# Attention over routed slots: smaller projection and output pieces, the routed score tiles in pairs, and one of three scalings on ScalarE

## The chip, the cores and the metric

The kernel runs on one core of one Trainium2 chip. The metric is the device time of one execution in microseconds (us). All data go in and come out once per execution. The engines are TensorE (PE in the profile; PEld are its weight loads), VectorE (DVE), ScalarE (ACT), GpSimd (POOL) and SyncE (SP), which issues nearly all DMAs. Each runs its own queue in order, and they wait for each other through semaphores.

## What is computed

A block of a transformer on x of 8 batches x 512 rows x 256 columns, with 8 heads of width 32 (values 64): a layer norm with modulation, an attention whose keys and queries go through routed expansions, a residual add, a second norm, a ternary-quantized matmul and a second residual add. Cut to the attention:

```python
logits = jnp.einsum('hbtd,dn->hbtn', q, Wgate)          # 4 routed expansions per head
w, idx = jax.lax.top_k(softmax(logits), 2)              # the row takes 2 of them, and 2 shared ones
rw = ...                                                # weights of the 6 expansions, 0 where not taken
qe = (q @ Wq_exp) * mask;  ke = (k @ Wk_exp) * mask     # R = 6 expansions
attn = softmax(einsum('rbqhd,rbkhd->rbhqk', qe, ke) / D ** 0.5)
o = einsum('rbqhd,rbqh->bqhd', einsum('rbhqk,rbkhd->rbqhd', attn, ve), rw)
o = (o * silu(g)).reshape(b, t, 512) @ Wo
x = x + ga * o;  h = layernorm(x) * (1 + cb) + sb
x = x + gb * (ternary_quantize(h) @ w_rram.T)
```

## The kernel before

The kernel gives each query row four slots: two shared expansions, and its first and second routed one. The order of all work is written out by hand in Python. For each batch `i` there are 8 heads `w`, and for each head 8 steps `j`; every engine's block walks through the same `(w, j)`. A batch thus has 64 score tiles. Step `j` is the tile of query block `t = j // 2` (128 rows) and kind `routed = j % 2`; a tile is two slots x 512 keys, two PSUM banks. `scores` holds three such tiles (`RING`).

For a tile TensorE makes two 128x512 score matmuls and, if it is routed, two more with four rows of masks (`rules`), which lie in two of the array's four row groups (`rule_rows`, by `w % 2`). It waits for `exp_done` of the tile three before (L1312). VectorE takes the negated maximum of each row (`nmax`, L1036). ScalarE makes the two exponentials with their sums (L776), and after the last tile of the head `ez` (L782). At step 1 of the next head VectorE works out `coef`, a factor for each row and slot (L952 to L956). GpSimd then scales slots 0, 1 and 2 of each of the four query blocks in place (`scale_slots`, L570), and VectorE adds slot 3, times its factor, to slot 0 (`mix`, L961) at the steps in `ADDS`, waiting for `scaled`.

Beside the tiles stand smaller products, by the table `BESIDE`: at `(w, j)` TensorE makes the listed items behind the step's score matmuls, into one of two PSUM banks in turn, and it first waits until the item two places before has been taken out of its bank (`bank_before`, `taken`). ScalarE takes hT, h2T, q, k, v, oT and AT, ahead of the same step's exponentials; VectorE takes qx (behind a ScalarE copy `stage`, L749), g (behind a tanh on ScalarE), lg, un, PV, ao and ff, behind the same step's maximum and mix. The items: AT is the sum and transposition of slots 0 to 2 of one query block (12 matmuls), four per head; qx are the expanded queries of a coming head; PV the product with the values of two heads; g, v, q, k, ao, ff the projections. `PV` is 512 rows wide, `v` is 384 columns wide for each query block, with a further item `vl` for the last 128 columns, and `ao` takes two query blocks.

VectorE also computes the statistics of both norms (`statistics`, L875 to L885), the routing in pairs of small operations over twelve steps from (4, 4) on, and the ternary values. GpSimd multiplies the queries with masks (`mask_queries`, L584), takes the square roots (`root`), and adds the residuals. SyncE's queue holds `load_keys`, `load_rules` and `load_queries` of each coming head: per head 8 query, 2 key, 2 rule, 1 `q4` and 2 mask DMAs. Ahead of the batches there is a prologue ("pre"), and behind them a tail.

## Time and profile before

| | us |
|---|---|
| median of 3 runs | 1381.46 (1379.86 to 1389.88) |
| the profiled execution, its own time | 1379.99 |
| its span in the profile, first to last instruction | 1378.2 |
| mean granted TensorE clock | 0.961 |

The span leaves 1.8 us of the execution's own time outside. In the rows below times are in us from the span's start, means in ns. "x2" counts instructions of one kind that follow each other; a row's length runs from the start of its first to the end of its last, and as matmuls are pipelined, the time that a group takes from TensorE is the distance to the next row's start. What stands behind "idle before" or in square brackets is how long the engine stood idle ahead of it and what ended that. An fp32 matmul is recorded as two instructions.

### The profile page before, as it was taken

The page shows a single profiled execution, that of the slowest core. Times are in us where ns is not written, and L with a number is a line of the kernel's source. Part 1 is how long each engine was busy: PE and PEld are TensorE (multiplying, and loading weights), DVE is VectorE, ACT ScalarE, POOL GpSimd, SP SyncE. Part 2 cuts the span into 40 slices and gives each one's busy share as a digit, 9 for nine tenths or more (in the row PEclk, how much of TensorE's full clock was granted, in tenths as well). Part 3 has the DMA queues.
Part 4 walks back from the last instruction along what each step waited for, and adds up shares of the span by engine and source line. Part 5 has one row for each costly group of instructions (what it writes and reads, how often), then busy time and mean ns, then how long its engine had stood idle before and what let it go on. Part 6 is the DMA issues. An engine that isn't in the chain of part 4 may idle for free.

```text
span 1378.2 us, 21682 instructions
## 1 busy us (share of the span) xinstructions
PE 1246.9 (90%) x7040; PEld 791.6 (57%) x7040; DVE 1131.8 (82%) x1745; ACT 992.6 (72%) x2648; POOL 826.4 (60%) x989
## 2 busy tenths in 40 slices
PE   7479989998999899999999989898999989998986
PEld 5136555755656555665656556575566655565564
DVE  3478889779997899879997799978898789978973
ACT  2178787777787687777877777886778777777871
POOL 0256565574875567566756649657576766666650
PEclk9579999999999999999999999999999999999998
DMA  6444334342543426343353335434254433533210
GB/s 184 110 125 122 105 91 128 98 110 80 142 113 94 111 66 169 83 119 101 85 147 97 95 94 143 107 84 122 69 141 115 98 85 89 149 104 92 64 39 16
DMA packets 100671, 144.26 MB, mean 105 GB/s; under 512 B 13128, under 2 KB 48328, under 8 KB 100560
## 3 DMA queue, kind: packets, MB, share of 16 engines
q1 hardware_dynamic: 100224, 142.34, 39.2%
q8 instruction: 57, 0.93, 0.3%
q10 hardware_dynamic: 336, 0.54, 0.2%
q14 instruction: 54, 0.44, 0.1%
HBM read 49.75 MB, written 9.19 MB: 43 GB/s over the span
## 4 chain that ended last, share of the span: by engine, by line
PE 54%; DVE 28%; ACT 7%; POOL 5%; issue 2%; DMA 2%; SPq 1%; POOLq 0%; ACTq 0%; DVEq 0%
PE aux L1124 40%; PE scores L1124 14%; DVE nmax L1036 12%; ACT probs L776 5%; DVE probs L961 3%; POOL probs L570 3%; POOL q4m L584 2%; DVE stats L875 1%; DVE gT L1056 1%; DMA M<-mask_rows 1%; DVE stage L1076 1%; DVE gT L1061 1%; DVE mv L880 1%; ACT AT L653 1%; DVE eq L945 1%
## 5 line engine op out<-in xcount | busy, mean ns | idle before, releaser
L776 ACT ACTIVATE probs<-scores,nmax 128x512 f32<-128x512 f32 x1024 | 695.5, 692 | 186.0 <-DVE nmax L1036 184.4
L570 POOL TENSOR_SCALAR probs<-probs,coef 128x512 f32<-128x512 f32 x762 | 565.8, 762 | 420.1 <-DVE coef L956 420.1
L1036 DVE TENSOR_REDUCE nmax<-scores 128x2 f32<-128x1024 f32 x512 | 619.9, 1218 | 59.8 <-PE scores L1124 56.5
L1124 PE MATMUL aux<-ident,probs 128*128 128x128 f32 x3072 | 396.6, 280 | 23.3 <-ACT AT L653 23.3
L1124 PE MATMUL scores<-keys,queries 128*128 128x512 f32 x1024 | 390.4, 471 | 17.5 <-ACT probs L776 16.6
L1124 PEld LDWEIGHTS aux<-ident,probs 128*128 128x128 f32 x3072 | 343.6, 143 | 77.4 <-issue 35.9
L1124 PEld LDWEIGHTS scores<-keys,queries 128*128 128x128 f32 x1024 | 171.5, 195 | 151.8 <-issue 80.9
L961 DVE SCALAR_TENSOR_TENSOR probs<-probs,coef 128x512 f32<-128x512 f32 x256 | 235.3, 920 | 0.9 <-ACT probs L681 0.9
L776 ACT ACTIVATION_READ_ACCUMULATOR probs<-scores,nmax 128x1 f32 x1024 | 215.7, 211 | 0.0
L584 POOL TENSOR_TENSOR q4m<-q,M 128x512 f32<-128x512 f32 x128 | 165.2, 1310 | 48.4 <-DMA M<-mask_rows 37.1
L653 ACT ACTIVATE AT<-aux 128x512 f32<-128x512 f32 x256 | 153.8, 601 | 48.6 <-PE aux L1124 44.8
L1124 PE MATMUL aux<-AT,v 128*64 128x512 f32 x512 | 116.9, 598 | 0.8 <-ACT AT L653 0.8
L1124 PE MATMUL scores<-rules 4*128 4x512 bf16 x512 | 100.5, 389 | 0.0
L1124 PE MATMUL aux<-q,foldS 128*32 128x512 f32 x256 | 70.3, 628 | 30.5 <-POOL q4m L584 30.1
L1076 DVE TENSOR_TENSOR stage<-aux,stage 128x512 fp32r<-128x512 f32 x64 | 44.2, 691 | 61.0 <-ACT stage L749 60.6
L1124 PEld LDWEIGHTS scores<-rules 4*128 4x128 bf16 x512 | 24.1, 91 | 95.0 <-issue 95.0
L1124 PE MATMUL aux<-Wv,hT 128*128 128x384 f32 (+1 forms) x256 | 64.4, 389 | 8.9 <-ACT v L653 8.9
L1124 PE MATMUL aux<-q4m,foldR 128*32 128x512 f32 x256 | 70.3, 629 | 0.0
L1124 PEld LDWEIGHTS aux<-AT,v 128*64 128x64 f32 x512 | 34.1, 136 | 62.7 <-issue 60.1
L749 ACT ACTIVATE stage<-aux 128x512 fp32r<-128x512 f32 x64 | 39.0, 609 | 42.6 <-PE aux L1124 32.1
L1124 PE MATMUL aux<-hT,Wg 128*128 128x512 f32 x128 | 61.8, 605 | 3.8 <-DVE stage L1076 3.8
L1124 PE MATMUL aux<-hT,Wq 128*128 128x512 f32 x64 | 39.9, 760 | 14.4 <-ACT AT L653 14.4
(140 smaller groups left out, 970.7 us busy)
## 6 DMA issues: line engine op xcount, KB each, us to landing
queries<-stage SPq DMA_DIRECT2D x508, 128.0 KB, 2.7
q<-q_rows SPq DMA_DIRECT2D x64, 256.0 KB
M<-mask_rows SPq DMA_DIRECT2D x128, 128.0 KB
keys<-kT SPq DMA_DIRECT2D x128, 128.0 KB, 2.6
xn<-x SPq DMA_DIRECT2D x8, 512.0 KB, 4.2
q_rows<-qT SPq DMA_DIRECT2D x8, 512.0 KB, 3.5
xs<-x SPq DMA_DIRECT2D x8, 512.0 KB, 9.1
out<-xh SPq DMA_DIRECT2D x7, 512.0 KB, 8.5
```

Source lines behind the costliest of these rows:

```text
L570: last = nc.gpsimd.tensor_scalar(e, e, coef[:, h % 2, t, s:s + 1], 1.0, ALU.mult, ALU.mult)
L584: nc.gpsimd.tensor_tensor(q4m[:, n, :], q4[:, a, :], M[:, a, n, :], ALU.mult).then_inc(q_masked, 1)
L653: return nc.scalar.activation(dst, src, func, **kw).then_inc(act_took, 1)
L749: nc.scalar.activation(stage[:, 0, :], bank(kind, item)[:], ACT.Copy).then_inc(high_ready, 1)
L776: e = nc.scalar.activation(probs[:, w % 2, t, s, :], tile[:, n, :], ACT.Exp, bias=nmax[:, w % 2, t, s:s + 1], accum_out=den[:, w % 2, t, s ...
L875: n = mark(nc.vector.bn_stats(stats[:, t, :], rows[:, t, :]))
L880: nc.vector.tensor_tensor(odd, stats[:, part, 1], stats[:, part, 4], ALU.subtract)
L945: link(nc.vector.tensor_tensor(by_tile(eq[:]), by_tile(oh), masked, ALU.mult))
L961: return nc.vector.scalar_tensor_tensor(acc, probs[:, h % 2, t, SUMS, :], coef[:, h % 2, t, SUMS:SLOTS], acc, ALU.mult, ALU.add)
L1036: nc.vector.tensor_reduce(nmax[:, w % 2, t, s0:s0 + 2], tile[:], X, ALU.max, negate=True).then_inc(nmax_ready, 1)
L1076: nc.vector.tensor_tensor(stage[:, 1, :], bank(kind, item)[:], stage[:, 0, :].bitcast(F32), ALU.subtract).then_inc(dve_took, 1)
L1124: return nc.tensor.matmul(out_, lhs, rhs, start=start, stop=stop, **kw)
```

## The change

- The order of a head's tiles becomes that of `TILE_AT`: unrouted 0, unrouted 1, routed 0, routed 1, unrouted 2, unrouted 3, routed 2, routed 3. TensorE issues the two routed tiles of a pair together at step 2 (and 6): four score matmuls, then four rule matmuls in four row groups, and one signal for both tiles. It first waits for the exponentials of the tile just before the last one. At steps 3 and 7 it has no tiles, only items.
- Items of steps 2 and 6 are taken out at steps 3 and 7 (`LATER`).
- `v` is now four items of 128 columns, `PV` two halves of 256 rows for each two heads, `ao` one item for each query block. Statistics and the ternary step are in halves; the closing part of the statistics (`moments`) is a step of its own. Many items stand at other steps: qx at step 3 behind an AT, k 1 and the values in later heads, `normalise` at (1, 0).
- ScalarE scales slot 2 of each query block of the head before (`third_scaled`) at steps 2, 4, 5 and 6, behind that step's exponentials; GpSimd scales slots 0 and 1. AT waits for both.
- The rules of a head are loaded by four DMAs, with its keys, into two buffers; before, two DMAs and four buffers.

```diff
 STEPS = 2 * QT
 QG = H * R * D // P
-FIRST_STATISTICS, FIRST_NORM, SECOND_STATISTICS = (0, 4), (1, 6), (3, 5)
-LOGIT_EXP, ROUTING, ROUTING_STEPS, TERNARY, COUNTS = (4, 3), (4, 4), 12, (6, 1), (7, 6)
+FIRST_STATISTICS, FIRST_MOMENTS, FIRST_NORM = ((0, 0), (0, 2)), (0, 4), (1, 0)
+SECOND_STATISTICS, SECOND_MOMENTS = ((3, 4), (3, 6)), (4, 0)
+LOGIT_EXP, ROUTING, ROUTING_STEPS, TERNARY, COUNTS = (4, 4), (4, 4), 12, ((6, 0), (6, 2)), (7, 7)
 PREPARES = ((2,), (3,), (4,), (5,), (6,), (7,), (H,), (H + 1,))
 DEPTH = 4
 TURN, SIDES, FOLD, FOLD_TAKEN, GATES = (3, 2), (3, 2), (4, 4), (4, 4), (4, 5)
 ADDS = {3: 0, 5: 1, 6: 2, 7: 3}
 SUMS = SLOTS - 1
+SCALES = {2: 0, 4: 1, 5: 2, 6: 3}
+TILE_AT = ((0, 0), (1, 0), (0, 1), (1, 1), (2, 0), (3, 0), (2, 1), (3, 1))
 TILES = H * STEPS
 RING = 3
-V1 = (H - 2) * DV
 KINDS = {
     "pre": (False, False, True), "first": (True, False, True), "mid": (True, True, True),
...
 BESIDE = {
-    (0, 0): [("AT", 6, 1, -1)], (0, 1): [("AT", 6, 2, -1)], (0, 2): [("qx", 2, 0)], (0, 3): [("AT", 6, 3, -1), ("g", 3, -1)],
-    (0, 4): [("v", 0, 0)], (0, 5): [("v", 1, 0)], (0, 6): [("v", 2, 0)], (0, 7): [("AT", 7, 0, -1), ("v", 3, 0)],
...
+    (0, 0): [("AT", 6, 1, -1)], (0, 1): [("AT", 6, 2, -1)], (0, 3): [("AT", 6, 3, -1), ("qx", 2, 0)], (0, 4): [("k", 1, 0)],
+    (0, 5): [("v", 0, 0)], (0, 6): [("AT", 7, 0, -1)], (0, 7): [("g", 3, -1)],
+    (1, 0): [("AT", 7, 1, -1)], (1, 1): [("AT", 7, 2, -1)], (1, 2): [("hT", 0, 1)], (1, 3): [("AT", 7, 3, -1), ("qx", 3, 0)],
+    (1, 4): [("PV", 3, 0, -1)], (1, 5): [("PV", 3, 1, -1)], (1, 6): [("AT", 0, 0, 0), ("hT", 1, 1)], (1, 7): [("ao", 0, -1)],
+    (2, 0): [("AT", 0, 1, 0)], (2, 1): [("AT", 0, 2, 0)], (2, 2): [("q", 0, 1)], (2, 3): [("AT", 0, 3, 0), ("qx", 4, 0)],
+    (2, 4): [("ao", 1, -1)], (2, 5): [("ao", 2, -1)], (2, 6): [("AT", 1, 0, 0)], (2, 7): [("ao", 3, -1)],
+    (3, 0): [("AT", 1, 1, 0)], (3, 1): [("AT", 1, 2, 0)], (3, 2): [("g", 0, 0)], (3, 3): [("AT", 1, 3, 0), ("qx", 5, 0)],
+    (3, 4): [("PV", 0, 0, 0)], (3, 5): [("PV", 0, 1, 0)], (3, 6): [("AT", 2, 0, 0)], (3, 7): [("q", 1, 1)],
+    (4, 0): [("AT", 2, 1, 0)], (4, 1): [("AT", 2, 2, 0)], (4, 2): [("lg", 1)], (4, 3): [("AT", 2, 3, 0), ("qx", 6, 0)],
+    (4, 4): [("g", 1, 0)], (4, 5): [("v", 1, 0)], (4, 6): [("AT", 3, 0, 0)],
+    (5, 0): [("AT", 3, 1, 0)], (5, 1): [("AT", 3, 2, 0)], (5, 2): [("h2T", 0, -1)], (5, 3): [("AT", 3, 3, 0), ("qx", 7, 0)],
+    (5, 4): [("PV", 1, 0, 0)], (5, 5): [("PV", 1, 1, 0)], (5, 6): [("AT", 4, 0, 0), ("h2T", 1, -1)], (5, 7): [("v", 2, 0)],
+    (6, 0): [("AT", 4, 1, 0), ("oT", 1)], (6, 1): [("AT", 4, 2, 0)], (6, 2): [("v", 3, 0)], (6, 3): [("AT", 4, 3, 0)],
+    (6, 4): [("k", 0, 1)], (6, 5): [("ff", 0, -1)], (6, 6): [("AT", 5, 0, 0)], (6, 7): [("ff", 1, -1), ("qx", 0, 1)],
+    (7, 0): [("AT", 5, 1, 0)], (7, 1): [("AT", 5, 2, 0)], (7, 2): [("g", 2, 0)], (7, 3): [("AT", 5, 3, 0), ("qx", 1, 1)],
+    (7, 4): [("PV", 2, 0, 0)], (7, 5): [("PV", 2, 1, 0)], (7, 6): [("AT", 6, 0, 0), ("un", 1)],
 }
+LATER = {2: 3, 6: 7}
 FRONT = {
     (3, 0): [("hT", 0, 1), ("hT", 1, 1)], (3, 4): [("q", 0, 1), ("q", 1, 1)], (4, 3): [("lg", 1)],
-    (5, 0): [("k", 0, 1), ("k", 1, 1)], (6, 0): [("oT", 1)], (6, 6): [("qx", 0, 1)], (7, 2): [("qx", 1, 1)],
+    (5, 0): [("k", 0, 1)], (6, 0): [("oT", 1)], (6, 6): [("qx", 0, 1)], (7, 2): [("qx", 1, 1)],
     (7, 4): [("un", 1)],
...
             def load_rules(b, h):
-                for n in range(S):
-                    sp.dma_start(rules[rule_rows(h % 2, n), h % DEPTH // 2, :, :],
-                                 mask_rows[bass.ds(b, 1), 3 * NE * h:3 * NE * (h + 1)].rearrange(
-                                     "b (k e) t -> (b e) k t", e=NE)[:, n::2 - n, :]).then_inc(rules_loaded[h % DEPTH], 16)
+                for u in range(2):
+                    for n in range(S):
+                        sp.dma_start(rules[rule_rows(u, n), h % 2, :, :],
+                                     mask_rows[bass.ds(b, 1), 3 * NE * h:3 * NE * (h + 1)].rearrange(
+                                         "b (k e) t -> (b e) k t", e=NE)[:, n::2 - n, :]).then_inc(rules_loaded[h % 2], 16)
...
-                        taken(sp, i, kind, ("ao", 1, -1))
+                        taken(sp, i, kind, ("ao", QT - 1, -1))
                         load_gate(i - 1, 1)
                     rel, h = divmod(w + 1, H)
                     if scores_ if rel == 0 else after and kind != "pre":
                         scores_are_past(rel, h - 2)
-                        if rel == 1:
-                            sp.wait_ge(k_low, (i + 1) * KC + KC)
+                        sp.wait_ge(k_low, (i + rel) * KC + (h // HG + 1))
                         load_keys(h)
+                        load_rules(i + rel, h)
...
                         if w < H - 2:
                             if k == 0:
                                 mask_queries(rel, h)
+                    if scores_ and (w, k) == (1, 0):
+                        low_of_k(1)
                     if after:
-                        if (w, k) == (1, 0):
+                        if (w, k) == (0, QT):
                             root(i + 1, 0)
-                        if (w, k) == (6, 3):
+                        if kind == "pre" and (w, k) == (5, QT):
+                            low_of_k(0)
+                        if (w, k) == (6, QT):
                             mask_queries(1, 0)
-                        if (w, k) == ((5, QT) if kind == "pre" else (6, QT)):
-                            low_of_k(0)
-                            low_of_k(1)
+                            if kind != "pre":
+                                low_of_k(0)
                         if (w, k) == (7, 0):
                             mask_queries(1, 1)
...
+                            for t in range(HALF * (k - 2), HALF * (k - 1)):
+                                last = nc.gpsimd.tensor_scalar(xh[:, t, :], xs[:, t, :], rstd[:, 1, t:t + 1],
+                                                               nbias[:, 1, t:t + 1], ALU.mult, ALU.add)
...
-                            elif name == "vl":
-                                take(item, v[:, :, V1:H * DV], src=bank(kind, item)[:].rearrange("p (t c) -> p t c", t=QT))
+                                take(item, v[:, :, P * n:P * (n + 1)], src=bank(kind, item)[:].rearrange(
+                                    "p (t c) -> p t c", t=QT))
                             elif name == "g":
                                 aux_is_full(act, i, kind, item)
                                 nc.scalar.activation(gT[:, n, :], bank(kind, item)[:], ACT.Tanh,
                         if after and (w, j) == FIRST_NORM:
                             normalise(i + 1)
                         if scores_:
-                            t, routed = j // 2, j % 2
+                            t, routed = TILE_AT[j]
                             m = i * TILES + w * STEPS + j
                             tile = scores[m % RING]
                             act.wait_ge(nmax_ready, m + 1)
                                     bias=nmax[:, w % 2, t, s:s + 1],
                                     accum_out=den[:, w % 2, t, s:s + 1])
                             e.then_inc(exp_done, 1)
+                        rel, h = mixing(w - 1)
+                        if j in SCALES and (scores_ if rel == 0 else before and kind != "tail"):
+                            act.wait_ge(coef_ready, (i + rel) * H + (h + 1))
+                            third = probs[:, h % 2, SCALES[j], SUMS - 1, :]
+                            nc.scalar.activation(third, third, ACT.Copy, scale=coef[:, h % 2, SCALES[j], SUMS - 1:SUMS]
+                                                 ).then_inc(third_scaled, 1)
+                        if scores_:
                             if j == STEPS - 1:
...
                         for kc in range(KC):
                             last = mm(ps[:], weight[:, kc, P * n:P * (n + 1)], hT[:, b % 2, kc, :], kc == 0, kc == KC - 1)
                     elif name == "v":
-                        for kc in range(KC):
-                            last = mm(ps[:, 0:V1], hT[:, b % 2, kc, P * n:P * (n + 1)], Wv[:, kc, 0:V1], kc == 0, kc == KC - 1)
-                    elif name == "vl":
                         for t in range(QT):
                             for kc in range(KC):
-                                last = mm(ps[:, P * t:P * (t + 1)], hT[:, b % 2, kc, P * t:P * (t + 1)], Wv[:, kc, V1:H * DV],
-                                          kc == 0, kc == KC - 1)
+                                last = mm(ps[:, P * t:P * (t + 1)], hT[:, b % 2, kc, P * t:P * (t + 1)],
...
                     elif name == "AT":
                         t = item[2]
                         pe.wait_ge(mixed, b * (H * QT) + (n * QT + t + 1))
+                        if (b, n) != (NB - 1, H - 1):
+                            pe.wait_ge(third_scaled, b * (H * QT) + (n * QT + t + 1))
                         for k in range(QT):
                             for s in range(SUMS):
                                 last = mm(ps[:, P * k:P * (k + 1)], probs[:, n % 2, t, s, P * k:P * (k + 1)],
                                           ident[:], s == 0, s == SUMS - 1, is_transpose=True)
                     elif name == "PV":
-                        taken(pe, i, kind, ("AT", 2 * n + 1, QT - 1, item[-1]))
+                        first = item[2] * (QT // 2)
+                        taken(pe, i, kind, ("AT", 2 * n + 1, first + QT // 2 - 1, item[-1]))
+                        cols = slice(P * first, P * (first + QT // 2))
                         for k in range(QT):
                             for a in range(2):
                                 h = 2 * n + a
-                                last = mm(ps[DV * a:DV * (a + 1), :], v[:, k, DV * h:DV * (h + 1)],
-                                          AT[:, a, k, :], k == 0, k == QT - 1)
+                                last = mm(ps[DV * a:DV * (a + 1), 0:HID], v[:, k, DV * h:DV * (h + 1)],
+                                          AT[:, a, k, cols], k == 0, k == QT - 1)
                     elif name == "ao":
-                        taken(pe, i, kind, ("PV", VC - 1, -1))
-                        for r in range(2):
-                            t = 2 * n + r
-                            for m in range(VC):
-                                last = mm(ps[:, r * HID:(r + 1) * HID], gT[:, m, P * t:P * (t + 1)], Wo[:, m, :],
-                                          m == 0, m == VC - 1)
+                        taken(pe, i, kind, ("PV", VC - 1, n // 2, -1))
+                        for m in range(VC):
+                            last = mm(ps[:, 0:HID], gT[:, m, P * n:P * (n + 1)], Wo[:, m, :], m == 0, m == VC - 1)
                     elif name == "ff":
-                        pe.wait_ge(xq_ready, b + 1)
+                        pe.wait_ge(xq_ready, KC * b + KC)
                         for r in range(2):
...
                         if kind == "tail" and (w, j) == (2, 0):
                             finish()
                         if scores_:
-                            t, routed = j // 2, j % 2
+                            t, routed = TILE_AT[j]
                             m = i * TILES + w * STEPS + j
                             a = w % 2
-                            q = slice(P * t, P * (t + 1))
+                            tiles = [(m, t), (m + 1, t + 1)][:0 if routed and t % 2 else 1 + routed]
                             if j == 0:
                                 pe.wait_ge(keys_loaded[a], loads(i, w, KEYS))
                                 pe.wait_ge(queries_loaded[w % DEPTH], loads(i, w, QUERIES, DEPTH))
-                            if j == 1:
-
-                                pe.wait_ge(rules_loaded[w % DEPTH], loads(i, w, RULES, DEPTH))
-
-                            if m >= RING:
-                                pe.wait_ge(exp_done, m - RING + 1)
-                            tile = scores[m % RING]
-                            for n in range(2):
-                                last = mm(tile[:, n, :], queries[:, w % DEPTH, S * routed + n, q],
-                                          keys[:, a, :],
-                                          True, not routed)
+                            if j == 2:
+
+                                pe.wait_ge(rules_loaded[a], loads(i, w, RULES))
+
+                            for k, u in tiles:
+                                if k >= RING:
+                                    pe.wait_ge(exp_done, k - RING + 1)
+                                for n in range(2):
+                                    last = mm(scores[k % RING][:, n, :],
+                                              queries[:, w % DEPTH, S * routed + n, P * u:P * (u + 1)], keys[:, a, :],
+                                              True, not routed)
                             if routed:
-                                for n in range(2):
-                                    group = rule_rows(a, n)
-                                    last = mm(tile[:, n, :], rules[group, w % DEPTH // 2, 0, q],
-                                              rules[group, w % DEPTH // 2, 1, :], False, True)
-                            last.then_inc(scores_full, 1)
+                                for k, u in tiles:
+                                    for n in range(2):
+                                        group = rule_rows(u % 2, n)
+                                        last = mm(scores[k % RING][:, n, :], rules[group, a, 0, P * u:P * (u + 1)],
+                                                  rules[group, a, 1, :], False, True)
+                            if tiles:
```

## Rows read from the trace of the kernel before

**Rows 1.** The page: busy time (share of the span) and instructions of each engine.
```profile
PE 1246.9 (90%) x7040; PEld 791.6 (57%) x7040; DVE 1131.8 (82%) x1745; ACT 992.6 (72%) x2648; POOL 826.4 (60%) x989
```
**Rows 2.** Busy time in one middle batch (columns as in the row's head).
```profile
core 0: us, PE busy (x) PEld busy (x) DVE busy (x) ACT busy (x) POOL busy (x), PEclk, DMA share, GB/s
562.62:722.24 159.62, 148.95 (x862) 94.56 (x861) 139.18 (x214) 122.68 (x330) 104.73 (x124) 1.00 0.42 109
```
**Rows 3.** The residual add, once a batch: first and last start of seven.
```profile
L607 POOL TENSOR_TENSOR xs<-xs,xh x7: 2371/2376/2382, 279.3 to 1249.4; 128x1024 f32<-128x1024 f32 x7
```
**Rows 4.** VectorE's timeline at `coef`, once a head: head 5 lies between these.
```profile
643.29 0.17 DVE L952 SCALAR_TENSOR_TENSOR coef<-ez,NM 128x16 f32<-128x16 f32 x1
...
662.55 0.17 DVE L952 SCALAR_TENSOR_TENSOR coef<-ez,NM 128x16 f32<-128x16 f32 x1
```
**Rows 5.** TensorE's timeline (start us, length us), one stretch of head 1.
```profile
562.65 0.71 PE L1124 MATMUL scores<-keys,queries 128*128 128x512 f32 x2
563.29 0.62 PE L1124 MATMUL aux<-q,foldS 128*32 128x512 f32 x2
...
564.28 0.73 PE L1124 MATMUL scores<-keys,queries 128*128 128x512 f32 x2
564.95 0.39 PE L1124 MATMUL scores<-rules 4*128 4x512 bf16 x2
565.27 1.53 PE L1124 MATMUL aux<-ident,probs 128*128 128x128 f32 x12
566.56 1.17 PE L1124 MATMUL scores<-keys,queries 128*128 128x512 f32 x4
567.66 0.39 PE L1124 MATMUL scores<-rules 4*128 4x512 bf16 x2
567.98 3.65 PE L1124 MATMUL aux<-AT,v 128*64 128x512 f32 x16
```
**Rows 6.** The same timeline in head 2: a 128-column piece of `v`.
```profile
590.54 2.05 PE L1124 MATMUL aux<-Wv,hT 128*128 128x128 f32 x16
592.35 0.71 PE L1124 MATMUL scores<-keys,queries 128*128 128x512 f32 x2
```
**Rows 7.** VectorE's timeline in head 1: a maximum, and two of the four mixes.
```profile
565.99 1.22 DVE L1036 TENSOR_REDUCE nmax<-scores 128x2 f32<-128x1024 f32 x1
567.13 1.03 DVE L961 SCALAR_TENSOR_TENSOR probs<-probs,coef 128x512 f32<-128x512 f32 x1
...
575.28 0.74 DVE L961 SCALAR_TENSOR_TENSOR probs<-probs,coef 128x512 f32<-128x512 f32 x1
```
**Rows 8.** ScalarE's timeline: a copy, an exponential pair, `normalise`, the six tail scales.
```profile
562.93 0.60 ACT L653 ACTIVATE AT<-aux 128x512 f32<-128x512 f32 x1 [0.22 <-PE aux L1124]
563.42 0.68 ACT L776 ACTIVATE probs<-scores,nmax 128x512 f32<-128x512 f32 x1
...
564.75 0.60 ACT L749 ACTIVATE stage<-aux 128x512 fp32r<-128x512 f32 x1
...
571.99 2.08 ACT L665 ACTIVATE xn<-xn,nbias,rstd 128x256 f32<-128x256 f32 x4
...
1339.27 3.77 ACT L681 ACTIVATE probs<-probs,coef 128x512 f32<-128x512 f32 x6
```
**Rows 9.** Groups by line over the whole run (busy us, mean ns | idle before).
```profile
L570 POOL TENSOR_SCALAR probs<-probs,coef 128x512 f32<-128x512 f32 x762 | 565.8, 762 | 420.1 <-DVE coef L956 420.1
L961 DVE SCALAR_TENSOR_TENSOR probs<-probs,coef 128x512 f32<-128x512 f32 x256 | 235.3, 920 | 0.9 <-ACT probs L681 0.9
L880 DVE TENSOR_TENSOR mv<-stats 128x4 f32<-128x4 f32 x15 | 13.6, 907 | 0.0
```
**Rows 10.** TensorE's timeline at a longer wait, late in the run.
```profile
1307.05 0.73 PE L1124 MATMUL scores<-keys,queries 128*128 128x512 f32 x2 [2.22 <-ACT probs L776]
```
**Rows 11.** The stretch behind that wait (columns as in rows 2).
```profile
1307.10:1313.00 5.90, 5.90 (x19) 3.88 (x20) 4.89 (x7) 4.40 (x13) 5.37 (x7) 0.71 0.00 0
```
**Rows 12.** The query loads of that batch in SyncE's queue: ns min/median/max.
```profile
L375 SPq DMA_DIRECT2D queries<-stage x64: 557/600/1597, 566.1 to 709.5; - x64
```

107 lines of the change are left out of this document (58 added, 49 removed), and 14 rows, old and new, of the table BESIDE.

## The prediction

> **What bounds the kernel now.** I read the page first: TensorE is busy for 90% of the span, VectorE 82%, ScalarE 72%, GpSimd 60% [rows 1]. The table by stretches says more: in a middle batch of 159.6 us TensorE is busy for 149.0, VectorE for 139.2, ScalarE for 122.7, GpSimd for 104.7, at full granted clock [rows 2]. Six batches follow each other at (1249.4 - 279.3) / 6 = 161.7 us [rows 3], 20.2 per head. So TensorE's own work is some 18.6 per head, and 1.3 to 1.6 per head is waiting. The timelines show where: a light head is TensorE's work without a gap, while in head 5 (643.3 to 662.6, 19.3 us) VectorE has no idle time, because the routing stands there [rows 4]. Two engines thus bound the kernel in turn, and ScalarE has 37 us of air in a batch. What keeps them apart is the ring: a tile's scores wait only for the exponentials three tiles back.
>
> **What TensorE saves.** A single unrouted tile costs 562.65 to 563.29 = 0.64, a routed one 564.28 to 565.27 = 0.99, of which the two rule matmuls 0.32, side by side in two row groups. Four score matmuls in a row cost 566.56 to 567.66 = 1.10, an AT 1.28 (565.27 to 566.56), a qx 0.99 (563.29 to 564.28) [rows 5]. A pair of routed tiles costs 1.98 before. After, it costs 1.10 plus the rules. The rule matmuls lie between 0.32 (all four side by side, as two are now) and 0.64 (two after two); I take 0.32, because each has a row group of its own, as the two have now. So 1.42 for a pair, 0.56 less; two pairs per head, less the 0.2 that neighbouring tiles without an item between them save already: 0.9 per head, 7 per batch. The Trainium skill (TensorE: Matmul & The Clock Gate, Part 3) gives four packed row tiles as 3.07 times as fast, not 4; by that four rule matmuls of 0.39 would last some 0.51, an estimate that adds 0.12 per pair and 15 us to the run; the 0.39 of two side by side [rows 5] neither confirms nor refutes it.
>
> **What the smaller pieces cost.** Sixteen records of 128 columns take 590.54 to 592.35 = 1.81 [rows 6], 0.113 each; sixteen of 512 in `PV` last 3.65 [rows 5], so a half takes about 1.8. The work is the same; at most each of the dozen more items per batch costs the 0.1 between groups, 9 us in the run, at least nothing. I take 0.3 per batch, inside the sizes used below (1.8 for a large item). More rule DMAs: two more per head at 0.6 [rows 12], all in SyncE's queue ahead of the `q4`, mask and query loads. They delay these by 1.2; the queries are needed a head later. Nothing, as long as that holds; without this cover 1.2 per head.
>
> **What ScalarE gains as work.** Six such scalings in the tail take 3.77, 0.63 each [rows 8]. The 252 new ones (63 heads x 4) are 159 us, 20 per batch: from 122.7 to 143 busy of 161. From below a copy out of PSUM bounds it, 562.93 to 563.42 = 0.49. I take 0.63, the same instruction. GpSimd loses 252 of 762 scalings [rows 9]; it is not the bound. VectorE's mixes show what is gained: 1.03 while GpSimd scales, 0.74 when it is done [rows 7], 0.92 in the mean; the four-element `mv` operations last 0.91 in the mean [rows 9]. A third of GpSimd's scaling gone gives VectorE at most a third of 256 x 0.18 = 46, 15 us, that is 0.25 per head.
>
> **The new order, by durations.** Call the start of a head's first routed pair zero.
> - First half. The pair's last rule matmul ends at 1.10 + 0.39 = 1.5; its maximum takes 1.22 [rows 7] to 2.75; the exponentials 563.42 to 564.75 = 1.33 [rows 8] to 4.1; then the new scaling to 4.7; only then is the item of step 2 taken, by `LATER`, to 5.3. TensorE has made that item and the AT of step 3 by 1.42 + 1.7 + 1.28 = 4.4, and qx, which needs the bank of the step-2 item, waits 0.9. Then qx 0.99, a tile 0.64, an item 1.8, a tile 0.64, an item 1.8: the second pair starts at 11.2. (ScalarE's own chain, qx stage, two tiles and a take, would allow 10.3.)
> - Second half, counted anew: 4.7 as above; AT 0.49 to 5.2; the item of step 7 to 5.7; exponentials to 7.0; `ez`, AT to 7.6; exponentials of the next head's first tile to 9.1. The next pair's second tile waits for these, its first does not (0.5 earlier), so it counts as 8.6. TensorE itself gets its bank back at 4.7 + 0.6 = 5.3, and two ATs and a tile (1.28 + 0.64 + 1.28) end at 8.5. So 8.6.
> - Sum 19.8 per head, 158.4 per batch. The heads differ: g at step 2 is freed by VectorE behind a tanh, +0.7 in heads 3 and 7; head 0 has nothing at step 2, -1.7; `normalise` (2.0 [rows 8]) now stands between the AT and the exponentials of (1, 0), +2.0; hT, h2T and `es` +1.1; ff with qx at (6, 7) +1.2; heads 4 and 7 without a ScalarE item at step 7, -1.0 together; rounding +0.1. Together 161.5.
> - VectorE's lumps come on top. The routing fills head 5 already [rows 4], and VectorE now also waits for the pair and for the late qx, about 1 each per head: +2.5 over heads 4 and 5. Counts, first moments and ternary +1.5. The first is a judgement from the timeline; the second comes from the `mv` operations held for 0.91 in the mean, which GpSimd's work beside them causes, and from the like in the counts. This is 165.5.
>
> The pairing gives TensorE 7 us per batch; the waits for the bank (0.9), for the next AT's bank (0.9) and for the exponentials take them back. What is late next is the maximum of the following tile, and behind it ScalarE.
>
> **The sum.** 165.5 - 161.7 = 3.8 per batch. Six middle batches, and the first and last at 0.8 as they lack items: 7.6 x 3.8 = 29. In front of the first batch one k product less, -2; in the tail the first half of PV is multiplied during the second, -1. From the profiled execution's 1380.0: 1406. The median of the runs shown lies 1.5 above it: 1407.
>
> **Rivals.**
> - *TensorE stays the bound* (faster). The waits for banks are covered since ScalarE runs ahead; then a batch loses 7 and what remains idle stays, 161.7 - 7 = 154.7, 1380 - 53 = 1327; with half of it 1353. For it: light heads are TensorE work alone, and the worst lumps (PV, statistics) become smaller. Against: the bank wait is in the code's order, behind one exponential and one scaling. It decides when TensorE's waiting grows by less than 0.9 per head, which is one of the two bank waits.
> - *Level.* Gains and waits cancel, VectorE's lumps vanish with its smaller share of contention: 161.5 per batch, 1376; up to 1395.
> - *Much slower.* Either the rules run two after two, +0.32 x 128 = 41, to 1448, or TensorE's waits become so long that its clock falls: behind an idle time of 2.22 us [rows 10] the granted clock is 0.71 over the next 5.9 us [rows 11], which loses 0.29 x 5.9 = 1.7. At such a fall in two heads of five (26 of 64) it costs 44, to 1451. Against: in the middle batch the clock stays 1.00 [rows 2], and the waits I find are 0.9 to 1.6.
> - *The scaling is the whole loss.* The same 1407, but without the two scalings on the chain (2 x 0.63 x 64 = 81) the rest of the change would give 1326. This concerns the cause, not the time, and has no chance of its own.
>
> The Trainium skill (TensorEngine Tiling (Array Packing), PSUM Bottleneck) warns that behind packed matmuls the evacuation of PSUM may become the bottleneck. The trace's idle time is with ScalarE now (37 us in the batch, [rows 2]), and this change spends 20 of it on another task.
>
> **Chances.** Forecast (1394 to 1430) 0.36; level 0.26; faster 0.26; much slower 0.12. About 1% is what a measurement of this kernel can tell from no change. So faster by over 1% 0.26, within 0.26, slower 0.48. The range leaves out half of the faster case and some of the slowest: 1350 to 1452. It takes in the cheaper scaling (0.49, twice per head on the chain: -18), the dearer rules (+41) and no lumps (-30). The forecast's own range is 1390 to 1430.
>
> **What would show it.** Right: TensorE waits in every head for a ScalarE take ahead of qx and ahead of the AT at (w+1, 0), 0.5 to 1 each; ScalarE busy 88% or more in a batch; heads of about 20 us with little spread; rules x4 in 0.39; GpSimd's scaling down by a third; mix under 0.9. Wrong: batches under 160 with TensorE busy over 93%; rules in 0.7; a mean clock under 0.95; VectorE's idle time larger behind ScalarE's `stage` than 1 per head.

## The result, and the profile after

The changed kernel takes 1498.61 us (median of 4, 1497.59 to 1506.54); the kernel before took 1380.66 beside it. The ratio is 1.086, 95% interval 1.079 to 1.093: slower by 118 us, where 26 were forecast. The profiled execution's span is 1495.8 us, with a mean granted TensorE clock of 0.929.

The page's busy times, to be read beside [rows 1]:

```profile
PE 1276.8 (85%) x7808; PEld 863.6 (58%) x7808; DVE 1112.0 (74%) x1791; ACT 1143.3 (76%) x2892; POOL 617.0 (41%) x737
```

One middle batch, and the first and last of seven residual adds, as in [rows 2] and [rows 3]:

```profile
583.43:761.40 177.97, 154.69 (x954) 104.85 (x953) 137.12 (x220) 142.20 (x360) 78.44 (x92) 0.95 0.37 98
...
L620 POOL TENSOR_TENSOR xs<-xs,xh x7: 2361/2369/2371, 296.8 to 1358.4; 128x1024 f32<-128x1024 f32 x7
```

A batch lasts (1358.4 - 296.8) / 6 = 176.9 us in place of 161.7. ScalarE has the 20 us more that were worked out, GpSimd a quarter less, VectorE 2 less. TensorE, which should have 7 less to do, is busy for 5.7 more, and 23 us are idle, where 10.7 were. The granted clock (behind the five busy times) is 0.95 in this batch in place of 1.00, so some of its matmuls last longer; `e12_pieces_alone` below shows that the new pieces add busy time too. The groups by line (busy, mean ns | idle before) for the rules, the new scaling and the mix, to be read beside [rows 9]:

```profile
L1154 PE MATMUL scores<-rules 4*128 4x512 bf16 x512 | 51.1, 390 | 0.0
L798 ACT ACTIVATE probs<-probs,coef 128x512 f32<-128x512 f32 x252 | 182.1, 723 | 0.0
L985 DVE SCALAR_TENSOR_TENSOR probs<-probs,coef 128x512 f32<-128x512 f32 x256 | 226.9, 886 | 3.1 <-POOL probs L580 2.8 <-ACT probs L695 0.3
```

TensorE's longest waits over the whole run (us in total, times, longest):

```profile
PE aux L1154 <- ACT AT L667: 59.5, 66, 2.5
PE scores L1154 <- ACT probs L789: 52.3, 41, 2.6
PE aux L1154 <- DVE gT L1087: 29.2, 16, 2.4
...
PE aux L1154 <- ACT h2T L667: 11.6, 7, 2.2
PE aux L1154 <- DVE unmasked L1096: 9.9, 7, 1.8
```

These are waits for a bank (`aux`) to be taken out, and for exponentials (`scores`). (Three dots stand for lines left out, here and below.) TensorE's timeline in head 1 shows each of them once:

```profile
607.27 0.73 PE L1154 MATMUL scores<-keys,queries 128*128 128x512 f32 x2 [1.94 <-ACT probs L789]
607.94 0.40 PE L1154 MATMUL scores<-rules 4*128 4x512 bf16 x4
...
612.42 0.62 PE L1154 MATMUL aux<-q,foldS 128*32 128x512 f32 x2 [2.19 <-ACT hT L667]
...
613.42 1.22 PE L1154 MATMUL scores<-keys,queries 128*128 128x512 f32 x2
614.57 3.04 PE L1154 MATMUL aux<-AT,v 128*64 128x256 f32 x16
...
618.21 1.95 PE L1154 MATMUL aux<-AT,v 128*64 128x256 f32 x16
...
621.21 0.39 PE L1154 MATMUL scores<-rules 4*128 4x512 bf16 x4
...
625.52 1.99 PE L1154 MATMUL aux<-Wo,gT 128*128 128x256 f32 x8 [2.01 <-ACT AT L667]
...
631.99 0.40 PE L1154 MATMUL scores<-rules 4*128 4x512 bf16 x4
```

```profile
603.74 2.15 ACT L679 ACTIVATE xn<-xn,nbias,rstd 128x256 f32<-128x256 f32 x4
...
613.40:617.50 4.10, 4.10 (x22) 2.07 (x18) 1.82 (x2) 3.33 (x10) 2.28 (x2) 0.58 0.26 54
```

The first wait is for the exponentials that `normalise` (2.15 on ScalarE) delays. The second, ahead of qx, is for the item of step 2, which is taken at step 3; behind it the granted clock is down, 0.58 over 4.1 us (two score matmuls need 1.15 where 0.64 is usual, the first half of PV 3.04 where the second needs 1.95). The third is for the AT of step 6, which is taken at step 7, ahead of the third item of steps 6 and 7. From first pair to second pair it is 13.3 us, and 10.8 to the next head's.

### The profile page after: what moved, and what is told of

It is laid out like the page before. It is cut to its first block and busy times, and to the rows that moved or that the text cites. A ratio compares the mean times of both kernels' runs of the same rounds, so it can differ in the third digit from the quotient of the medians.

```text
span 1495.8 us, 23492 instructions
## 1 busy us (share of the span) xinstructions
PE 1276.8 (85%) x7808; PEld 863.6 (58%) x7808; DVE 1112.0 (74%) x1791; ACT 1143.3 (76%) x2892; POOL 617.0 (41%) x737
## 5 line engine op out<-in xcount | busy, mean ns | idle before, releaser
L580 POOL TENSOR_SCALAR probs<-probs,coef 128x512 f32<-128x512 f32 x510 | 374.4, 757 | 667.2 <-DVE coef L980 667.2
L1154 PEld LDWEIGHTS aux<-ident,probs 128*128 128x128 f32 x3072 | 364.0, 147 | 89.6 <-ACT AT L667 35.0
L594 POOL TENSOR_TENSOR q4m<-q,M 128x512 f32<-128x512 f32 x128 | 147.9, 1178 | 126.5 <-DMA M<-mask_rows 70.0
L798 ACT ACTIVATE probs<-probs,coef 128x512 f32<-128x512 f32 x252 | 182.1, 723 | 0.0
L1154 PE MATMUL aux<-q,foldS 128*32 128x512 f32 x256 | 83.5, 737 | 75.4 <-DVE gT L1087 27.2
L1154 PE MATMUL aux<-AT,v 128*64 128x256 f32 x1024 | 132.0, 403 | 4.4 <-ACT AT L667 2.3
L1154 PEld LDWEIGHTS aux<-AT,v 128*64 128x64 f32 x1024 | 71.3, 144 | 62.4 <-issue 22.4
L1154 PE MATMUL aux<-Wv,hT 128*128 128x128 f32 x512 | 71.1, 298 | 16.3 <-ACT AT L667 16.3
L1154 PEld LDWEIGHTS aux<-Wv,hT 128*128 128x128 f32 x512 | 67.6, 210 | 21.1 <-ACT AT L667 17.9
L1154 PE MATMUL aux<-Wo,gT 128*128 128x256 f32 x224 | 56.2, 396 | 12.8 <-ACT AT L667 12.8
L1154 PEld LDWEIGHTS aux<-q,foldS 128*32 128x32 f32 x256 | 10.1, 116 | 94.4 <-DVE gT L1087 30.7
```

The costliest lines, as they stand in the source:

```text
L580: last = nc.gpsimd.tensor_scalar(e, e, coef[:, h % 2, t, s:s + 1], 1.0, ALU.mult, ALU.mult)
L594: nc.gpsimd.tensor_tensor(q4m[:, n, :], q4[:, a, :], M[:, a, n, :], ALU.mult).then_inc(q_masked, 1)
L798: nc.scalar.activation(third, third, ACT.Copy, scale=coef[:, h % 2, SCALES[j], SUMS - 1:SUMS]).then_inc(third_scaled, 1)
L1154: return nc.tensor.matmul(out_, lhs, rhs, start=start, stop=stop, **kw)
```

## The experiments

**First group: undo one part of the change.** `e1_third_back`: GpSimd scales all three slots.

```diff
-SCALES = {2: 0, 4: 1, 5: 2, 6: 3}
+SCALES = {}
...
-                def scale_slots(rel, h, t, n=SUMS - 1):
+                def scale_slots(rel, h, t, n=SUMS):
...
```

> The changed kernel with GpSimd scaling all three slots again; the pairing, the later takes and the small pieces stay. Theory S (the scaling on ScalarE stands ahead of the take that frees a bank, in both halves of a head, 2 x 0.63 us x 64 = 81 us, and its waits let TensorE's clock fall): 1498 - 81 = 1417 or less, as clock falls vanish with it; with those 30 to 50 us more, about 1380. Theory P (the paired signal and the takes one step later are the loss, the scaling only fills ScalarE's idle time): within 15 us of 1498. Theory G (VectorE held by GpSimd's work): slower than 1498, since GpSimd works more.

Measured: 1436.3, ratio to before 1.039 (1.033 to 1.046). 62 us of the loss go. Theory S had wanted 1417 or less, theory P 1483 or more, theory G a slower kernel: none holds, and the scaling is a part of the loss, not the whole.

`e2_unpaired`: each routed tile alone.

```diff
-                            tiles = [(m, t), (m + 1, t + 1)][:0 if routed and t % 2 else 1 + routed]
+                            tiles = [(m, t)]
```

> The changed kernel, but each routed tile's four matmuls are issued at its own step with its own signal (the rules two after two in time); order of tiles, later takes and ScalarE's scaling stay. Theory P (waiting for the exponentials of the tile just before last and one signal for two tiles): 2 x 0.5 to 1 us less waiting per head, minus 0.5 more TensorE work: 1498 - 64 x 1.5 = 1400 or so. Theory S: TensorE's work grows by 64 x 0.9 = 58 us, part of which lies in its idle time: 1498 to 1530.

Measured: 1479.3, ratio 1.069 (1.062 to 1.076). Faster by 19 where theory P wanted 100, and not slower as theory S had it: neither holds here.

`e3_no_later`: items of steps 2 and 6 are taken at their own step.

```diff
-LATER = {2: 3, 6: 7}
+LATER = {}
```

> The changed kernel, but items of steps 2 and 6 are taken out at their own step, ahead of that step's exponentials, in place of one step later. My reading of the trace after (TensorE waits ahead of qx and of the item of step 7 for a take that stands behind an exponential pair and a scaling): the take comes up to 1.33 + 0.63 = 2.0 us earlier, TensorE's waits of 1.3 to 2.5 us there vanish with the clock falls behind them, 1498 - 64 x 1 = about 1430, unless the exponentials wait for the item's product: the item is ready 0.3 us after the maximum, so that costs 0.3 twice per head, 40 us. Between 1420 and 1480. Rival: the late take is not what holds TensorE, then 1498 or more.

Measured: 1403.3, ratio 1.014 (1.007 to 1.021). One line gives back 95 us, more than the range I had set. Its waits of TensorE (us, times, longest):

```profile
PE scores L1154 <- ACT probs L789: 91.7, 85, 3.9
...
PE aux L1154 <- ACT AT L667: 12.4, 30, 1.9
```

The waits for banks are gone, 59.5 to 12.4 for AT alone. What is left are 91.7 us in 85 waits for exponentials; most of it stands inside the pairs, ahead of their second tile, whose place in the ring is freed by the tile just before last.

`e4_before_third`: the kernel before with ScalarE's scaling alone.

```diff
+SCALES = {2: 0, 4: 1, 5: 2, 6: 3}
...
+                            nc.scalar.activation(third, third, ACT.Copy, scale=coef[:, h % 2, SCALES[j], SUMS - 1:SUMS]
+                                                 ).then_inc(third_scaled, 1)
...
```

> The kernel before, with only the third slot's scaling moved from GpSimd to ScalarE at steps 2, 4, 5 and 6. Theory S (the scaling is on a chain only because of the pairs and the later takes; here the ring of three tiles leaves slack): 1381 plus at most 20 us. If the scaling itself is the cause, whatever the order: 1381 + 81 = 1460. Theory G (what GpSimd gives up frees VectorE): faster, down to 1366.

Measured: 1367.9, ratio 0.991 (0.988 to 0.994). That is close to theory G's 1366. In the old order ScalarE's new work costs nothing and the time falls by 1%. By this kernel's page VectorE is busy for 31 us less than in [rows 1], and ScalarE for 141 more. One of the operations that close the statistics, 0.907 long in the mean in [rows 9], lasts 0.157 here:

```profile
PE 1241.9 (91%) x7040; PEld 783.8 (57%) x7040; DVE 1100.4 (80%) x1745; ACT 1133.2 (83%) x2900; POOL 636.4 (47%) x737
...
L889 DVE TENSOR_TENSOR mv<-stats 128x4 f32<-128x4 f32 x15 | 2.4, 157 | 0.0
```

The kernel before shows what had held it: it starts beside GpSimd's multiplication of queries with masks, which has two inputs, and ends with it.

```profile
614.53 1.17 DVE L880 TENSOR_TENSOR mv<-stats 128x4 f32<-128x4 f32 x1
...
613.41 2.27 POOL L584 TENSOR_TENSOR q4m<-q,M 128x512 f32<-128x512 f32 x2
```

With a third of its scaling gone, GpSimd is through with that multiplication before VectorE comes to the statistics.

**Second group: parts together, and the clock.** `e6_no_later_unpaired` has the edits of e2 and e3, `e9_third_no_later` those of e1 and e3, `e5_third_back_unpaired` those of e1 and e2.

> The changed kernel with early takes and each routed tile issued alone; ScalarE's scaling and the small pieces stay. Theory C (two couplings, late takes and pairs, each let TensorE wait for ScalarE; without the late takes the waits lie ahead of the pairs, 92 us in the run before this): those waits go with the pairs, TensorE's work grows by at most 58: 1403 - 92 + 58 = 1369, with fewer clock falls 1350 to 1375. Rival (the pairing's gain in TensorE work outweighs its waits once takes are early): 1420 or more.

Measured: 1386.4, ratio 1.003 (0.999 to 1.006).

> The changed kernel with early takes and GpSimd scaling all three slots; pairs and small pieces stay. If the scaling on ScalarE costs only where the takes are late: 1403 or slower, up to 1420, as VectorE is held by GpSimd more often (ScalarE's scaling gave 15 us in the kernel before). If the scaling stays on the chain from one pair to the next (exponentials, scaling, takes, exponentials of the next head's first tile): 1403 - 40 = 1363.

Measured: 1384.1, ratio 1.000 (0.996 to 1.004).

> The changed kernel with GpSimd scaling all three slots and routed tiles alone; late takes and small pieces stay. If the three act one on another (theory C: each lengthens the same wait), the late takes alone cost little: 1380 to 1410, against 1436 with pairs. If the late takes cost the same 95 us in any company: 1369 + 95 = 1460.

Measured: 1432.7, ratio 1.034 (1.028 to 1.041). Of the three expectations the first hit neither of its values, the second lies between its two, the third fell between its two (1410 and 1460): the late takes alone cost half of the 95, neither little nor all. `e12_pieces_alone` has all three edits.

> The changed kernel with early takes, routed tiles alone, and GpSimd scaling all three slots: what is left are the small pieces, the new places of the items and the order of tiles. With early takes the three parts hardly act on each other (1384 and 1386 were measured with one of pairing and ScalarE's scaling each, 1403 with both): 1382 to 1395. If ScalarE's scaling saves 15 here as in the kernel before: 1386 + 15 = 1401. If the small pieces by themselves gain as their purpose would have it: 1370 or less.

Measured: 1385.5, ratio 0.998 (0.995 to 1.001), inside the first range. The time is level, but TensorE's busy time is not: 29.5 us more than in [rows 1], at nearly the same clock (0.956, before 0.961).

```profile
PE 1276.4 (92%) x7808; PEld 847.9 (61%) x7808; DVE 1162.9 (84%) x1791; ACT 1004.5 (72%) x2640; POOL 811.8 (59%) x989
```

Its pair partner e9 has 1235.5, so the pairs take 41 us off TensorE. With e12 all eight combinations are there:

| median us | ScalarE scales, pairs | ScalarE scales, no pairs | GpSimd scales, pairs | GpSimd scales, no pairs |
|---|---|---|---|---|
| late takes | 1498.6 | 1479.3 | 1436.3 | 1432.7 |
| early takes | 1403.3 | 1386.4 | 1384.1 | 1385.5 |

The late takes cost 95, 93, 52 and 47. ScalarE's scaling costs 62 and 47 with late takes, 19 and 1 with early ones. The pairs cost 19 and 17 beside ScalarE's scaling and nothing otherwise. The small pieces with their new places, the new order of tiles and the halved statistics come out even together; no run has the pieces without the rest. The kernel before, which ran beside each group, moved between 1381 and 1387 in its median, so differences of a few us in this table say nothing.

`e7_fill`: ahead of each qx of step 3 TensorE issues the next tile's two score matmuls twice in advance.

```diff
+                            if scores_ and j == 3 and item[0] == "qx":
+                                pe.wait_ge(exp_done, m + 1 - RING + 1)
+                                for r in range(2):
+                                    for n in range(2):
+                                        mm(scores[(m + 1) % RING][:, n, :], queries[:, w % DEPTH, n, 2 * P:3 * P], keys[:, a, :])
```

> The changed kernel; ahead of each qx of step 3, where TensorE waits for the late take, the next tile's four score matmuls (two of them twice) are issued once more in advance, 0.9 to 1.1 us of extra TensorE work that shortens no dependence. Clock theory (the falls behind waits of 2 us are a real part of the loss, five per batch at 1.7 us): most falls behind this wait vanish, up to 4 x 8 x 1.7 = 54 us faster, 1445 to 1480. If the clock's share is small: 1498, or up to 20 us more where the wait was shorter than the filling.

Measured: 1488.3, ratio 1.074 (1.067 to 1.081), with the mean clock of its profiled execution up from 0.929 to 0.951:

```profile
core 0: 1489.6 us, clock 0.951
```

Ten us less, short of the 1445 to 1480 of the clock theory. The intervals of the two ratios overlap, though all four runs (up to 1491.4) lie below all four of the changed kernel (from 1497.6). An estimate from spans and mean clocks: the lost clock, (1 - clock) times span, is 54 us before, 106 in the changed kernel and 73 here, so 33 of the 52 us added came back, and the time fell by 10. This points to a small part of the loss, but does not bound it: the filling takes TensorE's time itself, and falls remain.

**Third group: which late take, and a better version.** `e10_late_first` has `LATER = {2: 3}`, `e11_late_second` has `LATER = {6: 7}`.

> The changed kernel with the late take only at step 3 (items of step 2), early at step 6. Theory I (two separate places: the qx behind the late item of step 2 in every head but 0, and the item of step 7 behind the late AT of step 6): the late takes cost 95 together, and here the waits ahead of qx remain (2.2, 1.3, 2.4 us in heads 1, 5, 7, less elsewhere): 1403 + 45 = 1450, between 1435 and 1465. Rival J (the whole cost is in heads with three items at steps 6 and 7): 1403 to 1415.

Measured: 1470.0, ratio 1.061 (1.056 to 1.066), 5 above the range. TensorE's idle time ahead of qx, 75.4 us in the changed kernel and 17.9 in e3 (of which 16.4 for GpSimd), is 88.1 here.

> The changed kernel with the late take only at step 7 (items of step 6), early at step 2. Theory I: the waits ahead of the third item of steps 6 and 7 remain (2.0 in head 1, 2.5 in head 5, 1.3 in head 7), 1403 + 50 = 1453. Rival J: 1490 or more. If both places share one wait, so that either alone costs nearly all: both this and the run with only the first late near 1490.

Measured: 1417.2, ratio 1.025 (1.019 to 1.031), 36 below theory I's 1453; ahead of qx TensorE is idle for 23.8. Against 1403 without late takes, the first costs 67, the second 14, both 95. There are two places, as theory I says, with other sizes: the first, ahead of qx, is the dear one, and the second costs 28 once the first is there. By the starts of the rule matmuls, e10's first halves of a head are longer than e3's by 2.2 in head 1, 3.0 in head 5 and 3.9 in head 7, and in sum by next to nothing over the other five.

`e13_before_third_stats`: e4 with the statistics in halves.

```diff
-FIRST_STATISTICS, FIRST_NORM, SECOND_STATISTICS = (0, 4), (1, 6), (3, 5)
+FIRST_STATISTICS, FIRST_MOMENTS, FIRST_NORM = ((0, 2), (0, 3)), (0, 4), (1, 6)
+SECOND_STATISTICS, SECOND_MOMENTS = ((3, 4), (3, 6)), (3, 7)
...
```

> The kernel before with ScalarE's scaling of the third slot (1368 measured), and the statistics in halves at (3, 4) and (3, 6) with their closing part at (3, 7), the first ones at (0, 2), (0, 3) and (0, 4). If VectorE's lump at (3, 5), where a step lasts 6.4 us in the mean, holds TensorE (2.2 us once a batch) and can be spread: 1368 - 8 x 1.5 = 1356. If VectorE only has the same work a step later: 1368, within 5.

Measured: 1349.5, ratio 0.973 (0.969 to 0.978): a further 18 us, where 12 were expected. The closing operations were short in e4 already, so they are not the reason. TensorE's waits for the bank of an AT are shorter by 14.5 us, here and in e4:

```profile
PE aux L1143 <- ACT AT L656: 35.4, 39, 1.8
...
PE aux L1133 <- ACT AT L655: 49.9, 46, 2.2
```

The head whose statistics were spread, head 3, lasts 19.1 in place of 21.2, from `ez` to `ez`, which fits the lump that the expectation names.

**Fourth group: two open pieces.** `e14_add_last` moves GpSimd's second residual add behind the scalings of head 7.

```diff
-                        if (w, k) == (7, 2):
+                        if (w, k) == (7, QT):
```

> The changed kernel with GpSimd's second residual add behind the scalings of head 7 in place of between them. If that add holds VectorE's mix for 2 us, and the g behind it frees the bank 2 us late: head 7 is 2 to 3 us shorter in seven batches, 1498 - 18 = 1480. If the mix is held by something else, or the bank is late anyway: 1498 within 5.

Measured: 1481.5, ratio 1.073 (1.069 to 1.076), 17 faster, as expected. In the changed kernel, the timelines of VectorE, GpSimd and TensorE in head 7 had shown why:

```profile
743.59 2.67 DVE L985 SCALAR_TENSOR_TENSOR probs<-probs,coef 128x512 f32<-128x512 f32 x1
746.19 0.68 DVE L1087 SCALAR_TENSOR_TENSOR gT<-gT,aux 128x512 f32<-128x512 f32 x1
```

```profile
743.35 2.37 POOL L632 TENSOR_TENSOR xh<-xs,xh 128x1024 f32<-128x1024 f32 x1
```

```profile
746.91 1.07 PE L1154 MATMUL aux<-q,foldS 128*32 128x512 f32 x2 [2.42 <-DVE gT L1087]
```

The mix starts during GpSimd's add and ends 0.5 behind it; g frees the bank behind the mix, and TensorE waits 2.42, with the granted clock down behind it. In e14 no mix lasts over 1.74 (ns, min/median/max):

```profile
L985 DVE SCALAR_TENSOR_TENSOR probs<-probs,coef x256: 735/743/1742, 87.8 to 1448.4; 128x512 f32<-128x512 f32 x128
```

`e15_best_add_last`: the same move in e13.

> The kernel before with ScalarE's scaling, statistics in halves (1349 measured) and the residual add behind the scalings of head 7. If the held mix reaches TensorE there too: up to 7 x 2 = 14 us faster, 1336. If the ring of three tiles covers it: 1349, within 4.

Measured: 1343.2, ratio 0.974 (0.971 to 0.977), against e13's 0.973. The move had little to win here: in e13 no mix lasts over 1.84 (below), as the add does not hold one to its end there. Whether a held mix would reach TensorE in the old order stays open.

```profile
L975 DVE SCALAR_TENSOR_TENSOR probs<-probs,coef x256: 734/744/1841, 92.9 to 1311.6; 128x512 f32<-128x512 f32 x128
```

`e16_qx_behind_tile`: in the changed kernel every qx of step 3 stands first at step 4.

```diff
...
-    (1, 0): [("AT", 7, 1, -1)], (1, 1): [("AT", 7, 2, -1)], (1, 2): [("hT", 0, 1)], (1, 3): [("AT", 7, 3, -1), ("qx", 3, 0)],
-    (1, 4): [("PV", 3, 0, -1)], (1, 5): [("PV", 3, 1, -1)], (1, 6): [("AT", 0, 0, 0), ("hT", 1, 1)], (1, 7): [("ao", 0, -1)],
+    (1, 0): [("AT", 7, 1, -1)], (1, 1): [("AT", 7, 2, -1)], (1, 2): [("hT", 0, 1)], (1, 3): [("AT", 7, 3, -1)],
+    (1, 4): [("qx", 3, 0), ("PV", 3, 0, -1)], (1, 5): [("PV", 3, 1, -1)], (1, 6): [("AT", 0, 0, 0), ("hT", 1, 1)], (1, 7): [("ao", 0, -1)],
...
```

> The changed kernel with qx at step 4 in place of step 3: TensorE computes the next unrouted tile while the bank of the late item is still full. Bank theory (TensorE's idle time ahead of qx is the loss): 0.64 of the wait is filled and the exponentials of step 3 no longer wait for qx's copy, 1.0 us per head: 1498 - 56 = 1440. Rival (the wait only moves on, as ScalarE's chain is as long): 1485 to 1498.

Measured: 1465.2, ratio 1.062 (1.057 to 1.066), between the two values. 33 of the 56 came, by useful work in the wait and, as expected before the run, because the exponentials of step 3 no longer stand behind qx's copy; the two are not told apart. The bank is often still full when qx comes: TensorE's idle time ahead of qx (behind the last bar) is hardly less than in the changed kernel, whose line stands second.

```profile
L1154 PE MATMUL aux<-q,foldS 128*32 128x512 f32 x256 | 75.2, 668 | 66.7 <-DVE gT L1087 20.2
...
L1154 PE MATMUL aux<-q,foldS 128*32 128x512 f32 x256 | 83.5, 737 | 75.4 <-DVE gT L1087 27.2
```

## Why the prediction was right or wrong

- **What bounds the kernel.** Right: TensorE and VectorE in turn, with air in ScalarE. e4 shows the air: 141 us more on ScalarE, and the time falls.
- **What TensorE saves.** Right for the rules, too high for the pair. The pairs took 41 us off TensorE's busy time (e12 to e9), where 0.9 a head, 58, had been worked out. The rules are busy for 51.1 us in all, where two after two they were 100.5, so four last as long as two. The Trainium skill's 3.07 times (TensorE: Matmul & The Clock Gate, Part 3), from which 0.51 had been estimated, a figure for tiles of 32 rows, does not hold for these matmuls of four rows: four end after 0.39 to 0.40, and the measurement decides.
- **Small pieces.** In time they cost about nothing together with what else e12 keeps (0.998). In TensorE's work they were priced too low: 0.3 per batch forecast, some 3.8 measured (busy 931.3 in e12 and 908.4 before, over six batches each, at clocks of 0.97 and 0.98, so perhaps 1.5 of it is the clock); it is part of why TensorE's busy time did not fall.
- **ScalarE's work.** The amount was right (142.2 busy in the batch, 143 forecast; 0.72 long, 0.61 from start to start). That it costs only where it stands on a chain was right, too: 1 us, or even a gain of 15, where it does not.
- **First half of a head, 11.2 plus differences.** The mechanism was right: wait ahead of qx behind the late take. By the starts of the rule matmuls over the six middle batches, the halves last 9.7, 12.7, 10.8, 12.2, 11.5, 13.4, 9.5 and 14.7 in heads 0 to 7. Heads 2 and 3, worked out as 11.2 and 11.9, came within 0.4; head 6 was shorter. Heads 1 and 5 are 1.5 and 2.2 longer. In head 1's timeline qx starts 5.2 behind the pair, as worked out (5.3), and from there to the second pair it takes 7.7 in place of 5.9, at the fallen clock; for head 5 the clock is the likely cause, and in e7 both are shorter by some 0.8. Head 7 is longer by 2.8: by the held mix, as e14 shows (12.2 with the add moved).
- **Second half, 8.6: the step that failed.** Measured 11.2, 11.3, 8.5, 8.7, 11.3, 12.8, 10.2, 10.1 in heads 0 to 7. With its differences (`normalise`, ff with qx, no item in heads 4 and 7) the forecast makes 71 of the eight second halves and 90 of the first; measured are 84 and 95. So 13 of the 17 us that are missing stand in the second halves. Heads 2 and 3 came within 0.1, and head 0 has its `normalise`. But in heads 1 and 5 three items stand at steps 6 and 7, and it is the third, not the next head's AT, that waits for the bank; behind it come itself, two tiles and two ATs: 5.3 + 1.7 + 0.64 + 1.28 + 0.64 + 1.28 = 10.8. In head 5 the third item, a piece of `v`, takes 3.68 by itself where 1.8 was priced, as the clock is down (0.54) behind a wait of 2.53. I had added this delay for ScalarE and for head 6 only. With early takes (e3) these two last 9.1 and 10.0, so 2.2 and 2.8 us of them go with the late take. Head 4 (10.8 in e3) and head 7 (10.4) keep their length, so there it is not the late take. In head 4 the routing fills VectorE, busy for 10.62 of 11.00 us (the third busy time in the first line), and TensorE waits for exponentials ahead of single tiles and of the pair, which has one tile of slack less:

```profile
684.00:695.00 11.00, 7.47 (x49) 5.24 (x48) 10.62 (x20) 8.92 (x24) 0.00 (x0) 1.00 0.50 140
...
687.08 0.70 PE L1154 MATMUL scores<-keys,queries 128*128 128x512 f32 x2 [1.18 <-ACT probs L789]
...
694.37 0.73 PE L1154 MATMUL scores<-keys,queries 128*128 128x512 f32 x2 [1.64 <-ACT probs L789]
...
695.04 0.39 PE L1154 MATMUL scores<-rules 4*128 4x512 bf16 x4
```

- **VectorE's lumps, +4 per batch.** The sum of halves is 178.7 a batch, where 161.5 had been worked out ahead of the lumps. Of these 17.2, heads 1 and 5 have 6.9 in their second halves (4.4 by the third item as worked out above, the rest with the fallen clock in head 5 at least), and head 7 has 2.8 in its first by the held mix. For VectorE stand head 4's second half, about 3 (2.5 had been forecast for heads 4 and 5), and perhaps head 7's, 2, whose cause no run shows.
- **The sum.** 3.8 a batch had been forecast, 15.2 came (176.9 - 161.7), times 7.6 = 116. So the direction was right, and the size short by the terms above. (The residual adds and the halves mark slightly different stretches, hence 176.9 and 178.7.) The causes that the rivals named were partly there: the clock's mean fell from 0.961 to 0.929, the scaling cost 62 where it stood. "The scaling is the whole loss" fell with e1, and with e4 for the other order. What I had not asked is which of the parts multiplies the others: the late takes do, at 47 us alone and 95 with ScalarE's scaling ahead of them.
- **Evacuation of PSUM** (the Trainium skill, TensorEngine Tiling (Array Packing), PSUM Bottleneck). The trace agrees in kind: the rules got twice as fast, and TensorE waits 52 us for exponentials and over 100 for banks. But it is the order of the takes, not their amount: with early takes the banks' waits nearly vanish at the same amount of work.
- **The signs.** Of those for "right", the rules (0.39), GpSimd's scaling (510 in place of 762) and the mix (0.886) came; ScalarE's share of a batch was 80% and not 88%, heads lasted 19.3 to 26.3, and TensorE's waits for ScalarE reached 2.6. Of those for "wrong", the mean clock under 0.95 came.

Left open: how the 23 us that `e16` did not bring split between the bank and ScalarE's chain; the clock's share, which e7 does not bound; and why ScalarE's scaling, the pairs and the late takes cost more together than alone, which the table shows and no trace was read for. No run had `normalise` at its old place in the new order.

## What to carry to other kernels

Where products alternate between two banks, price a later take by the item two places behind it, which needs the same bank. Write down, for every step with three items in a row, which take frees the third's bank and what stands ahead of that take in its queue. Work given to an engine with idle time may cost nothing (0.991 here, in the old order) and may cost most of its length where another engine waits for an instruction behind it (62 us, of 81 worked out for two of the four scalings). Two tiles under one signal cost 17 to 19 us here beside ScalarE's scaling and nothing without it. A ring with one more tile might take that away; no run tried it.

## What the runs showed that I had not expected

- A GpSimd operation with two inputs can hold a VectorE operation with two inputs until it ends: the residual add (2.37 us) a mix (2.67 in place of 0.74), and the multiplication with masks (1.15) a tiny closing operation (0.907 in the mean, 0.157 away from it in e4). The Trainium skill (GPSIMD Engine Reference, 1. Specifications) has the two share their SBUF interfaces when VectorE reads two inputs there; the trace agrees.
- Four rule matmuls in four row groups end as early as two in two, 0.39 to 0.40 us.
- Cutting products into smaller pieces left the time level and still gave TensorE 29.5 us more busy time (e12).
- Behind some waits TensorE's granted clock falls to the lower level, 1.2 GHz: behind the one of 2.19 us in head 1 it is 0.58 in the mean over 4.1 us (two score matmuls 1.15 in place of 0.64), behind the one of 2.01 in the same head it stays at 1.00. Yet keeping TensorE busy ahead of each qx gave some 10 us of 118.
